# Causal attention on 64-key blocks: two 64-column tiles for the scores, two 64-row tiles for the values

### What is the reference?

```python
q = jnp.einsum('bsd,hed->bhse', x, W_Q)
k = jnp.einsum('bsd,hed->bhse', x, W_K)
v = jnp.einsum('bsd,hed->bhse', x, W_V)
scores = jnp.einsum('bhse,bhme->bhsm', q, k) * scale
causal = jnp.triu(jnp.ones((seq_len, seq_len), dtype=bool), k=1)
scores = jnp.where(causal, jnp.float32(-1000000000.0), scores)
pattern = jax.nn.softmax(scores, axis=-1)
z = jnp.einsum('bhsm,bhme->bhse', pattern, v)
out = jnp.einsum('bhse,hde->bsd', z, W_O)
```

### What does the change do?

The tokens of each sequence are laid out in another order: of the four 64-token quarters the last two are exchanged (0, 1, 3, 2), in the input, the mask, the positions and the output. The scores of a unit are made by five matmuls instead of two. Each has 64 queries as its weights and writes one half (64 partitions) of the score bank: 256 + 64 columns in the lower half, 128 + 64 + 128 in the upper. Regions that are always masked, 64 x 128 numbers, are not computed; they are zeroed once. The values are made by four matmuls instead of two, each over 64 of the 128 keys of a block: the lower half of the array streams 256 + 64 columns into bank 6, the upper 192 + 128 into bank 7. VectorE copies bank 6 to zT as before and then adds bank 7 to 192 of its 256 columns, one instruction more per unit. Each unit now uses both banks, so its value matmuls wait until the unit before it has been copied and added.

```diff
--- before.py
+++ after.py
@@ -47,6 +47,7 @@
 NBAS = 8
 FCH = 5
 LOOKBACK = 8
+HB = P // 2
 FP8_MAX = 448.0
 ROUND = 1.5 * 2.0 ** 20
 LN_EPS, TOP_EPS = 1e-5, 1e-8
@@ -72,7 +73,7 @@
         xT = sb("xT", [P, KD, TOK])
         ident = sb("ident", [P, P])
         identb = sb("identb", [P, P], BF16)
-        causal = sb("causal", [P, 2 * P])
+        causal = sb("causal", [P, 3 * P])
         kidx = sb("kidx", [P, SEQ])
         rowsel = sb("rowsel", [P, 4])
         cos_t = sb("cos_t", [P, SEQ])
@@ -937,9 +938,11 @@
                 if n is not None:
                     pe.wait_ge(S["d_mx"], n)
                 bk, q0 = bank[2 + b % 2], b * SEQ
-                pe.matmul(bk[:, 0:P], QA[par][:, q0:q0 + P], QB[par][:, q0:q0 + P], start=True, stop=True)
-                pe.matmul(bk[:, P:3 * P], QA[par][:, q0 + P:q0 + SEQ], QB[par][:, q0:q0 + SEQ], start=True,
-                          stop=True).then_inc(S["d_s"], 1)
+                for rows, c, q, k, width in ((0, P, 2, 0, SEQ), (HB, P, 3, 0, P), (HB, P + 3 * HB, 3, 3, HB),
+                                             (HB, 0, 1, 0, P), (0, 0, 0, 0, HB)):
+                    ins = pe.matmul(bk[rows:rows + HB, c:c + width], QA[par][:, q0 + q * HB:q0 + (q + 1) * HB],
+                                    QB[par][:, q0 + k * HB:q0 + k * HB + width], start=True, stop=True)
+                ins.then_inc(S["d_s"], 1)
 
             def turn(n, b):
                 pe.wait_ge(S["d_nd"], n + 1)
@@ -948,17 +951,22 @@
                                        ident[:, :])
                 ins.then_inc(S["d_tr"], 1)
 
-            def values(n, h, par, b):
+            def values(n, h, par, b, only=False):
+
                 pe.wait_ge(S["d_evB" if b >= 2 else "d_evA"], 3 * h + 3)
                 pe.wait_ge(S["d_pt"], n + 1)
-                bk = bank[6 + b % 2]
-                pe.matmul(bk[:, 0:SEQ], VD[par][:, 2 * b, :], PT[b % 2][:, 0:SEQ], start=True, stop=False)
-                pe.matmul(bk[:, P:SEQ], VD[par][:, 2 * b + 1, :], PT[b % 2][:, SEQ:3 * P], start=False,
+                if not only:
+                    pe.wait_ge(S["d_z"], 2 * n)
+                lo, up, pt = slice(0, HB), slice(HB, P), PT[b % 2]
+                pe.matmul(bank[6][:, 0:SEQ], VD[par][lo, 2 * b, :], pt[lo, 0:SEQ], start=True, stop=False)
+                pe.matmul(bank[7][:, HB:SEQ], VD[par][up, 2 * b, :], pt[up, HB:SEQ], start=True, stop=False)
+                pe.matmul(bank[7][:, P:SEQ], VD[par][up, 2 * b + 1, :], pt[up, SEQ:3 * P], start=False, stop=True)
+                pe.matmul(bank[6][:, P:P + HB], VD[par][lo, 2 * b + 1, :], pt[lo, SEQ:SEQ + HB], start=False,
                           stop=True).then_inc(S["d_pv"], 1)
 
             def mm(i, out):
                 pe.wait_ge(S["ld_woD"], 16)
-                pe.wait_ge(S["d_z"], 4 * (HEADS - 1) + i // 2 + 1)
+                pe.wait_ge(S["d_z"], 8 * (HEADS - 1) + 2 * (i // 2) + 2)
                 for h in range(HEADS):
                     ins = pe.matmul(out, zT[:, h * TOK + i * P:h * TOK + (i + 1) * P], woD[:, h, :],
                                     start=(h == 0), stop=(h == HEADS - 1))
@@ -981,7 +989,7 @@
                         score(h + 1, 1 - par, 0, n)
                     nxt((0, 2, 4, 5)[b])
                     if b > 0:
-                        values(n - 1, h, par, b - 1)
+                        values(n - 1, h, par, b - 1, only=first and b == 1)
                     elif not first:
                         values(n - 1, h - 1, 1 - par, 3)
                     if b < 2:
@@ -1044,9 +1052,9 @@
                 dve.wait_ge(S["d_s"], n + 1)
                 dve.memset(spare[:, b:b + 1], 0.0)
                 e, bk = E2[b % 2], bank[2 + b % 2]
-                dve.tensor_tensor_reduce(e[:, 0:P], bk[:, 0:P], causal[:, P:2 * P], 1.0, 3.0e38, ALU.add, ALU.min,
+                dve.tensor_tensor_reduce(e[:, 0:P], bk[:, 0:P], causal[:, 0:P], 1.0, 3.0e38, ALU.add, ALU.min,
                                          nmax[:, b, 0:1])
-                dve.tensor_tensor_reduce(e[:, P:3 * P], bk[:, P:3 * P], causal[:, :], 1.0, 3.0e38, ALU.add, ALU.min,
+                dve.tensor_tensor_reduce(e[:, P:3 * P], bk[:, P:3 * P], causal[:, P:3 * P], 1.0, 3.0e38, ALU.add, ALU.min,
                                          nmax[:, b, 1:2]).then_inc(S["d_mx"], 1)
 
             def norm(n, b):
@@ -1057,13 +1065,22 @@
                 dve.tensor_scalar(e[:, 0:P], e[:, 0:P], rec[:, b, 0:1], None, ALU.mult)
                 dve.tensor_scalar(e[:, P:3 * P], e[:, P:3 * P], rec[:, b, 1:2], None, ALU.mult).then_inc(S["d_nd"], 1)
 
+            dve.memset(bank2[1][0:HB, :].rearrange("p (a n) -> p a n", a=2)[:, :, HB:P], 0.0)
+            dve.memset(bank2[1][HB:P, :].rearrange("p (a n) -> p a n", a=2)[:, :, SEQ:SEQ + HB], 0.0)
             for c in (1, 3, 5):
                 evac(0, 0, c)
             unit_max(0, 0)
 
-            def out_evac(n, b):
+            def out_copy(n):
+
                 dve.wait_ge(S["d_pv"], n + 1)
-                dve.tensor_copy(zT[:, ds(n * SEQ, SEQ)], bank[6 + b % 2][:, 0:SEQ]).then_inc(S["d_z"], 1)
+                dve.tensor_copy(zT[:, ds(n * SEQ, SEQ)], bank[6][:, 0:SEQ]).then_inc(S["d_z"], 1)
+
+            def out_add(n):
+
+                dve.wait_ge(S["d_z"], 2 * n + 1)
+                z = zT[:, ds(n * SEQ + HB, SEQ - HB)]
+                dve.tensor_tensor(z, bank[7][:, HB:SEQ], z, ALU.add).then_inc(S["d_z"], 1)
 
             def body(h, par, first, look):
                 for b in range(4):
@@ -1072,12 +1089,15 @@
                     if look or b < 3:
                         unit_max(n + 1, (b + 1) % 4)
                     if b > 0 or not first:
-                        out_evac(n - 1, (b + 3) % 4)
+                        out_copy(n - 1)
                     if look and b != 2:
                         evac(h + 1, 1 - par, (1, 3, None, 5)[b])
+                    if b > 0 or not first:
+                        out_add(n - 1)
 
             a_loop(dve, body)
-            out_evac(4 * HEADS - 1, 3)
+            out_copy(4 * HEADS - 1)
+            out_add(4 * HEADS - 1)
 
             def residual(i, bk, r):
                 return dve.tensor_tensor(r, bk[:, 0:D], xtok[:, i, :], ALU.add)
@@ -1622,6 +1642,11 @@
             tail_pool(pool, "F")
 
 
+def halves(x):
+
+    return np.ascontiguousarray(x.reshape(x.shape[0], 4, HB, *x.shape[2:])[:, [0, 1, 3, 2]]).reshape(x.shape)
+
+
 def layout(i):
 
     c = np.ascontiguousarray
@@ -1631,15 +1656,17 @@
...
+    x = halves(i["x"]).reshape(TOK, D)
...
+    pos = halves(np.arange(SEQ)[None])[0]
...
+    late = np.where(pos[None, :] > pos[:, None], f(1e9), f(0)).astype(f)
+    a["causal"] = c(np.concatenate([late[:P, :P], late[P:]], 1))
+    a["kidx"] = c(np.broadcast_to(pos.astype(f), (P, SEQ)))
...
-    return r.results[0]["out"].reshape(BATCH, SEQ, D)
+    return halves(r.results[0]["out"].reshape(BATCH, SEQ, D))
```

More of the change, by code:

```diff
@@ L1633, in layout @@
     a = {}
-    x = i["x"].reshape(TOK, D)
+    x = halves(i["x"]).reshape(TOK, D)
     ctx = i["ctx_2048"].reshape(TOK, D)
-    a["xT"], a["ctxT"] = rows(x.T), rows(ctx.T)
+    pos = halves(np.arange(SEQ)[None])[0]
+    a["xT"], a["ctxT"] = rows(x.T), rows(halves(i["ctx_2048"]).reshape(TOK, D).T)
     a["xtok"] = rows(x, NT)
@@ L1639, in layout @@
     a["ident"] = np.eye(P, dtype=f)
-    a["causal"] = np.where(np.arange(-P, P)[None, :] > np.arange(P)[:, None], f(1e9), f(0)).astype(f)
-    a["kidx"] = c(np.broadcast_to(np.arange(SEQ, dtype=f), (P, SEQ)))
+    late = np.where(pos[None, :] > pos[:, None], f(1e9), f(0)).astype(f)
+    a["causal"] = c(np.concatenate([late[:P, :P], late[P:]], 1))
+    a["kidx"] = c(np.broadcast_to(pos.astype(f), (P, SEQ)))
     sel = np.zeros((P, 4), f)
@@ L1650, in layout @@
     inv = (f(1.0) / np.power(f(10000.0), np.arange(half, dtype=f) / f(half))).astype(f)
-    ang = (np.arange(SEQ, dtype=f)[None, :] * inv[:, None]).astype(f)
+    ang = (pos.astype(f)[None, :] * inv[:, None]).astype(f)
     a["cos"] = c(np.tile(np.cos(ang).astype(f), (4, 1)))
@@ L1691, in layout @@
     a["woE"] = c(i["L1_xattn_W_o"].reshape(HEADS, DE, D).transpose(1, 0, 2))
-    a["seg"] = c(i["itok_BxS_0_1023"].reshape(NT, P).T)
+    a["seg"] = c(halves(i["itok_BxS_0_1023"]).reshape(NT, P).T)
     g = np.concatenate([i["L1_ffn_w_gate"], i["L1_ffn_shared_w_gate"]], 1).reshape(D, FCH, 1, 256)
```

### Where does the old version spend its time?

The page is one execution under the profiler, slowest core; times in us unless marked ns, Lnnn a source line. Parts: engine busy times, 40 slices in busy tenths (PEclk is TensorE's granted clock), DMA queues, the critical chain, the costliest instruction groups (busy, mean ns, idle before and its releaser), DMA issues.

```text
span 944.2 us, 14774 instructions
## 1 busy us (share of the span) xinstructions
PE 885.1 (94%) x5024; PEld 592.1 (63%) x5024; DVE 581.8 (62%) x1868; ACT 420.1 (44%) x1050; POOL 75.2 (8%) x145
## 2 busy tenths in 40 slices
PE   6899999787799999999999999998999999999996
PEld 4455554374358587776777778884666666784553
DVE  4578787477944455454554544215888888546765
ACT  3467676326430344444444443003777777413221
POOL 1000000021102820000000000111000000020101
PEclk9899999788799999999999999999999999999997
DMA  9500000010200001010010100002000000000000
GB/s 323 213 2 1 1 1 2 22 35 0 90 1 1 18 18 34 17 33 17 17 33 17 33 0 1 0 1 112 1 1 0 0 0 0 2 1 1 12 11 23
DMA packets 8494, 25.84 MB, mean 27 GB/s; under 512 B 1824, under 2 KB 4256, under 8 KB 7456
## 3 DMA queue, kind: packets, MB, share of 16 engines
q1 hardware_dynamic: 8448, 25.23, 7.7%
HBM read 24.18 MB, written 1.05 MB: 27 GB/s over the span
## 4 chain that ended last, share of the span: by engine, by line
PE 88%; DVE 5%; ACT 3%; issue 2%; DMA 1%; POOL 0%; SPq 0%; POOLq 0%; DVEq 0%; ACTq 0%
PE bank L917 12%; PE bank L1348 7%; PE bank L490 7%; PE bank L923 6%; PE bank L963 6%; PE bank L1130 5%; PE bank L1118 4%; PE bank L520 4%; PE bank L1147 3%; PE bank L464 3%; PE bank L1138 3%; PE bank L1154 3%; PE bank L865 3%; PE bank L955 3%; PE bank L941 3%; PE bank L855 2%
## 5 line engine op out<-in xcount | busy, mean ns | idle before, releaser
L917 PE MATMUL bank<-xT,wD 128*128 128x512 f32 x256 | 120.1, 593 | 1.1 <-ACT att L1006 1.1
L1013 ACT ACTIVATE E<-E,nmax 128x128 f32<-128x128 f32 (+1 forms) x128 | 57.1, 447 | 77.4 <-DVE nmax L1049 77.4
L628 ACT ACTIVATE att<-bank 128x1024 f32<-128x1024 f32 x64 | 65.5, 1024 | 57.0 <-PE bank L490 57.0
L1066 DVE COPY big<-bank 128x256 f32 (+1 forms) x64 | 27.2, 425 | 103.4 <-PE bank L956 103.3
L642 DVE TENSOR_REDUCE rope_t<-bank 128x4 f32<-128x1024 f32 x64 | 78.0, 1222 | 12.1 <-PE bank L482 12.1
L293 POOL TENSOR_SCALAR vareps<-mv 128x1 f32<-128x1 f32 x48 | 13.5, 282 | 743.1 <-DVE mv L275 653.9
L1348 PE MATMUL bank<-big,xT 128*128 128x512 f32 x160 | 72.6, 596 | 0.0
L302 ACT COPY xT<-bank 128x256 f32<-128x256 f32 x32 | 11.9, 373 | 126.9 <-PE bank L248 126.9
L917 PEld LDWEIGHTS bank<-xT,wD 128*128 128x128 f32 x256 | 46.2, 190 | 34.4 <-issue 31.6
L1130 PE MATMUL bank<-keys,att 128*128 128x256 f32 x256 | 65.8, 380 | 0.7 <-DVE nmax L1247 0.7
L1029 ACT COPY PT<-bank 128x384 f32<-128x384 f32 x64 | 30.6, 478 | 78.2 <-PE bank L947 78.2
(11 more groups left out here) (219 smaller groups left out, 1816.2 us busy)
## 6 DMA issues: line engine op xcount, KB each, us to landing
wD<-in_wD SPq DMA_DIRECT2D x16, 384.0 KB, 3.1
big<-in_wF SPq DMA_DIRECT2D x1, 2560.0 KB, 8.6
big<-in_woE SPq DMA_DIRECT2D x1, 2048.0 KB, 18.0
woD<-in_woD SPq DMA_DIRECT2D x1, 2048.0 KB, 8.1
xT<-in_xT SPq DMA_DIRECT2D x1, 1024.0 KB, 5.1
keys<-in_wqk SPq DMA_DIRECT2D x1, 1024.0 KB, 7.1
woD<-in_ctxtok SPq DMA_DIRECT2D x2, 512.0 KB, 9.1
big<-in_ctxT SPq DMA_DIRECT2D x1, 1024.0 KB, 9.4
```

Source lines behind the costliest of these rows:

```text
L628: act.activation(et(r, kt)[:, pair * 1024:(pair + 1) * 1024], bank2[2][:, :], ACT.Exp).then_inc(S["a_ex"], 1)
L917: ins = pe.matmul(bk[:, :], wD[par][:, c % 2, k, :], xT[:, k, (c // 2) * 512:(c // 2) * 512 + 512], start=(k == 0), stop=(k == KD - 1))
L1013: ins = act.activation(E2[b % 2][:, c], E2[b % 2][:, c], ACT.Exp, scale=-1.0, bias=nmax[:, b, s:s + 1], accum_out=sums[:, b, s:s + 1])
```

### How long did it take before?

| | before |
|---|---|
| median of 3 runs | 946.05 us (944.79 to 947.85) |
| profiled execution, its own time | 946.11 us |
| span in the trace | 944.2 us |
| TensorE matmul busy | 885.1 us (94%), 5024 instructions |
| TensorE weight load busy | 592.1 us (63%) |
| VectorE busy | 581.8 us (62%) |
| ScalarE busy | 420.1 us (44%) |
| share of TensorE in the chain that ended last | 88% |
| VectorE busy from 500 to 600 us (causal loop) | 46.31 us |
| VectorE copy of one unit's 256 value columns (L1066) | 425 ns |
| granted clock from 435 to 640 us | 1.00 of full speed |

### What happened to the run time?

Change in run time: +3.6%.

The changed kernel took 980.13 us (median of 4 runs, 977.4 to 982.83) against 946.43 us before (4 runs, 944.79 to 947.85): ratio 1.0357, 95% interval 1.0323 to 1.039. It is 33.7 us slower, outside the range of the prediction and on the other side.

What follows compares the result with a forecast made beforehand. The prediction took TensorE to bound the causal loop: 14 us gained by shorter streams, cut by narrow pieces to 9 us net, with the addition under 1 us, gave 937 us, range 929 to 950 us (faster 0.70, within 0.3% 0.12, slower 0.18).

Steps and rivals of the forecast that it cites:

- TensorE bounds the loop: Causal loop: its chain of waits runs on TensorE without a gap, score and value matmul pairs taking 0.65 us each per unit.
- both halves run side by side: Score and value matmuls: the two array halves, 320 columns each, stream at the same time, as tiles did in cross attention.
- The feared case: A second pass on a busy half holds back the other half's passes: pairs about 0.75 us, kernel 959 us; slower given 0.18.
- The gain from fewer columns: Score and value pairs: 320 columns for 384 cuts each from 0.65 to 0.54 us, 0.22 us per unit, 14 us over 64.
- The price of narrow pieces: Two 64-column passes in a half cost 0.04 us more each, losing up to 0.08 of each pair's 0.11 us; most should hide.
- VectorE's addition hides: Causal loop: the 192-column addition, about 0.4 us per unit, hides except in the last head, where it costs under 1 us.
- the sum: Causal loop: 0.22 us per unit from shorter streams, less what narrow pieces lose, put at 0.14 us net, 9 us in all.

### Why was the prediction wrong?

The prediction was 937 us, 9 us faster. The kernel took 980.13 us, 33.7 us slower than 946.43.

The main cause: TensorE loses 0.15 to 0.25 us at each change between two ways of dividing its array, and the new kernel has four of them in almost every one of the 64 units, where there had been none. At each, the stream in progress ends, some 0.1 us pass, and the first weight load of the next piece, which otherwise runs under the matmul before it, stands in the open for another 0.05 to 0.1 us. Three numbers show it. With the kernel before and only its score matmuls cut into two 64-column tiles each, which streamed as many columns per half as the whole array had, the time rose by 19.8 us, 0.31 us per unit for two such changes. With the changed kernel reordered so that scores and values stand side by side, the same matmuls with three changes per unit instead of four took 966.43 us, 13.7 us less, 0.21 us for the one that went; as narrow pieces and small weight loads were all still there, they are not the cause. And in the changed kernel the untouched projection and the untouched transposes, each behind a tiled piece, grew from 1.78 to 2.00 us and from 0.33 to 0.48 us. The Trainium skill, page TensorEngine Tiling (Array Packing), section Key Properties, has this as a rule: "Changing tiling mode (not just tile) drains the TensorE". The traces agree, with 0.10 to 0.14 us between the last value column and the load for the transposes behind it, and the reordered kernel shows that going from 64-column tiles to 64-row tiles is such a change too, with 0.70 us from the first score load to the first value load.

Point by point:

- That TensorE bounds the loop was right. Both traces' chains run on it there without a wait for another engine, and the loss is TensorE's own, 259.7 to 291.6 us from first to last projection.
- That both halves run side by side was right. In the changed kernel the values' streams fill about 0.55 us, where 320 columns in each half need 0.54. The feared case, in which a waiting pass on one half holds back the other, did not come; the kernel was slower for another reason.
- The gain from fewer columns, 0.11 us for each pair of matmuls, was right. With scores alone tiled, the cut from 384 to 320 columns per half was worth 6.3 us, 0.10 us per unit (965.45 us with four tiled matmuls, 959.19 us with the five shorter pieces). For the values it was not measured by itself.
- The price of narrow pieces, up to 0.08 us of each pair's gain, was too high. It was taken from untiled 64-column passes behind 96-column loads; in tiles, passes of 64 columns followed each other after 0.06 us.
- That VectorE's addition hides was right. With it cut from 192 columns to one the kernel still took 979.86 us.
- The step that failed is the sum's lack of a term for going into and out of the tiles. It took the tiled pieces as if the rest ran on beside them. In the chain of one unit the pieces behind the four changes took more than their columns need: scores 0.69 us for 0.54, the projection 2.00 for 1.78, values 0.79 for 0.54, transposes 0.48 for 0.33. That is 0.77 us per unit, against 0.22 us of gain: 49 us lost and 14 won, 35 net, where 33.7 were measured. The halves alone bear it out, 13.5 us more than the kernel before with only the scores tiled and 17.7 us with only the values; the 2.4 us by which their sum misses the whole are within the scatter of these runs.

The term could have been read before. The cross attention of the kernel before was used as proof that column tiles overlap, and what its weight loads show did not enter the sum (L1147 are values in two 64-column tiles, L1138 the whole-array transposes behind them):

```profile
693.08 0.63 PEld L1147 LDWEIGHTS bank<-PT,kvtok 128*64 128x64 f32 x8 [0.84 <-ACT PT L1220]
694.09 0.42 PEld L1138 LDWEIGHTS bank<-ident,csg 128*128 128x128 f32 x4 [0.39 <-issue]
694.09 0.66 PE L1138 MATMUL bank<-ident,csg 128*128 128x128 f32 x4
```

From the first load of the tiled piece to the first load of the full-array piece behind it lie 1.01 us, while eight 256-column passes in two tiles stream for 8 x 0.107 = 0.85 us. The rest, 0.16 us, is the way in and out, and the open load of L1138 comes on top. Its mark is that the first matmul of L1138 starts at 694.09 too, with its own load, and not some 0.1 us behind it. "[0.39 <-issue]" by itself is no such mark: idle time of this kind stands ahead of weight loads also where nothing is tiled, 60 times and 15.8 us in all ahead of the transposes in the causal loop of the kernel before.

One order of the experiments missed at first. Putting the values straight behind the scores saved a change of tiling but came down only to 977.22 us, as most value loads then began 0.24 us after the end of ScalarE's copy of the transposed scores, which they need: they waited for it. With a projection between that copy and the values, and the copies out of the projection banks moved ahead on ScalarE and VectorE to suit, the gain appeared (966.43 us).

### What carries over to other kernels?

Before tiling a matmul, count how often the array's division changes, and price each change from a trace; here 0.15 to 0.25 us, the time of 180 to 300 columns of one pass. Tiling pays when the time saved in a tiled stretch exceeds its way in and its way out together, so gather tiled work of one kind into long stretches. Here a tiled stretch saved 0.11 us and paid 0.31 us and more for the two.

When a row is taken as proof of overlap, read its start against the start of the piece behind it, not its own length alone.

### What was unexpected of the hardware?

- A change between 64-column tiles and 64-row tiles costs as much as one from or to the whole array: 0.70 us from the first score load to the first load behind it in both cases.
- Within one way of tiling, narrow work is cheap: 64-column passes 0.05 to 0.06 us apart, and ten 64-column weight loads in 0.62 us beside the streams.
- The way out of tiles, read from the values, is 0.10 to 0.14 us without a stream and then an open load, worth 0.06 us ahead of the transposes and 0.10 us ahead of a projection. How much of the first part is the array emptying and how much is something else was not separated.
